# Sums by source handed from group to group on the matrix engine, with two groups of adding DMAs in flight

**Profile.** How to read it: one execution, slowest core, us unless ns; L and a number is a source line. 1 busy time by engine, 2 the same in 40 slices (tenths; PEclk the granted TensorE clock), 3 DMA queues, 4 the chain that set the end, 5 groups by cost and what they waited for, 6 DMA issues and landing times. The chain is left out here.

```text
span 5754.1 us, 108618 instructions
## 1 busy us (share of the span) xinstructions
PE 4054.2 (70%) x21192; PEld 3148.3 (55%) x21192; DVE 2875.9 (50%) x12684; ACT 3040.8 (53%) x7819; POOL 3056.2 (53%) x3081
## 2 busy tenths in 40 slices
PE   4555578899999899997888853332666965526666
PEld 3545567788888898994555532222332554413333
DVE  5666667645555677775666641111552553312222
ACT  4666679766666899984666630000013553314544
POOL 6666557644443555546777758887137045550000
PEclk8898899999999999996767665555899988759999
DMA  6655533455555455555555533333999754538887
GB/s 121 150 152 148 147 106 113 126 150 149 149 149 145 148 174 168 172 162 137 143 147 147 152 102 62 62 62 47 240 304 317 215 138 99 103 38 266 271 271 246
DMA packets 888954, 891.30 MB, mean 155 GB/s; under 512 B 102898, under 2 KB 754121, under 8 KB 888583
## 3 DMA queue, kind: packets, MB, share of 16 engines
q1 hardware_dynamic: 758695, 723.95, 41.2%
q0 software_dynamic: 129888, 163.79, 15.5%
HBM read 543.27 MB, written 349.34 MB: 155 GB/s over the span
## 5 line engine op out<-in xcount | busy, mean ns | idle before, releaser
L555 POOL TENSOR_TENSOR dO<-dX,b 128x256 f32<-128x256 f32 x391 | 286.0, 732 | 797.7 <-DMA xy_d<-dO 720.8
L678 PE MATMUL bank<-dT,w1r 128*128 128x256 f32 x1564 | 457.7, 418 | 250.6 <-ACT dhid L637 248.2
L827 ACT ACTIVATE M<-bank 1x129 f32<-1x129 f32 (+2 forms) x591 | 158.3, 268 | 785.7 <-PE bank L815 728.3
L1544 POOL DMA_INDIRECT xy_d<-AG,acc_x x198 | 308.6, 1558 | 383.7 <-ACT AG L1876 166.7
L1602 PE MATMUL bank<-YE,P 128*128 128x128 f32 x792 | 189.8, 429 | 441.8 <-DMA YE<-ye_d,rr 441.8
L678 PEld LDWEIGHTS bank<-dT,w1r 128*128 128x128 f32 x1564 | 282.2, 201 | 337.0 <-issue 285.4
L787 POOL DMA_INDIRECT G<-a_d,ss_i x396 | 382.3, 965 | 140.7 <-issue 91.7
L692 PE MATMUL bank<-w2lr,dhid 128*128 128x128 f32 x3128 | 436.2, 285 | 0.8 <-DVE dO L574 0.7
L692 PEld LDWEIGHTS bank<-w2lr,dhid 128*128 128x128 f32 x3128 | 420.5, 202 | 12.3 <-DVE dO L574 1.3
L1602 PEld LDWEIGHTS bank<-YE,P 128*128 128x128 f32 x792 | 171.1, 325 | 460.6 <-issue 332.8
L1988 DVE TENSOR_TENSOR x<-xyb,bank 128x512 f32<-128x512 f32 x196 | 134.7, 687 | 524.9 <-PE bank L2002 524.9
(11 more groups left out here) (213 smaller groups left out, 12250.5 us busy)
## 6 DMA issues: line engine op xcount, KB each, us to landing
xy_d<-dO SPq DMA_DIRECT2D x390, 256.0 KB
xyb<-xy_d SPq DMA_DIRECT2D x195, 512.0 KB
dX<-in_x_dram SPq DMA_DIRECT2D x390, 128.0 KB
ys<-xy_d SPq DMA_DIRECT2D x195, 256.0 KB
yb<-xy_d SPq DMA_DIRECT2D x195, 256.0 KB
out_dram<-x SPq DMA_DIRECT2D x195, 256.0 KB, 2.7
KQ<-keys_d SPq DMA_DIRECT2D x297, 128.0 KB
a_d<-OUT SPq DMA_DIRECT2D x198, 128.0 KB
```

The lines of the kernel that those rows point to most:

```text
L555: pool.tensor_tensor(dO[0:P, b, :, 0:F], dX[0:P, b, :, :], b2[0:P, :].unsqueeze(1).to_broadcast([P, J, F]), ALU.add) \
L678: last = pe.matmul(bank[1][:, m * W:m * W + J * P], w1r[:, m * 128:(m + 1) * 128], dT[:, b % 2, 0:J * P], start=True, stop=True)
L827: act.activation(M[0:1, nb, nj, 0:width], sums[0:1, j, 0:width], ACT.Copy).then_inc(carried.sem, 1)
L1544: pool.indirect_dma_start(xy_halves, bass.IndirectOffsetOnAxis(ap=index[:, t:t + 1], axis=0), AG[:, b, a, :], None, compute_op=ALU.add).th ...
```

**Old kernel.**

| | us |
|---|---|
| median of 3 runs | 5761.86 (5757.47 to 5771.38) |
| the profiled execution, its time | 5756.26 |
| the profiled execution, its span | 5754.1 |

**Computes.**

```python
h = relu(layernorm(x))                       # third layer
agg = segment_sum(h[dst], src, N)            # edges summed by source
h = (1.0 + eps) * h + agg
h = relu(batchnorm(h @ w1 + b1, gamma1, beta1))
h = relu(batchnorm(h @ w2 + b2, gamma2, beta2))
x = x + h
h = relu(layernorm(x))                       # fourth layer
v = h @ W
x = x + segment_sum(edge_weight[:, None] * v[dst], src, N)
```

**Modification.** The sum of a source that also occurs in the next group is no longer added to DRAM by its own group. A second comparison, `Q`, marks where the next group has the same source, and TensorE adds the row of `AG` into the next group's sum by nine more matmuls a group, in the y stage and in the x stage; only the last of a chain of groups adds the row (`later` is zero), the others go to the rows behind the table. So the adds of a group wait for those of the group two before, and there are twice as many rows behind the table. In the y stage the gathers go: the tiles of `ye_d` are loaded in order (`YC`), and TensorE spreads the row that closes a node's run over the run's edges (`R`, from the node keys `KD`). The closing row of a tile's last run, which may lie in a later tile, is put into the tile's first row ahead of the stage, by two gathers of 99 rows and one write (`TAILS`). The setup builds the masks for it.

```diff
@@ declarations
-    xy_d = dram("xy_d", [N + GT * 128, 2 * F])
+    xy_d = dram("xy_d", [N + 2 * GT * 128, 2 * F])
...
-        trash = sb("trash", [128, GT])
+        trash = sb("trash", [128, 2, GT])
+        key_q = sb("key_q", [128, T])
+        closes = sb("closes", [128, T])
+        rep_p = sb("rep_p", [128, T])
+        tail_i = sb("tail_i", [128, 2], i32)
@@ setup
...
+                    dve.tensor_copy(rows_f[:, 6], rows_f[:, 5]).then_inc(setup_c.sem, 1)
+                    done()
+                    dve.memset(rows_f[:, 6, :, 127:128], -3.0).then_inc(setup_c.sem, 1)
...
+                    dve.tensor_copy(key_q[:, :], bank[7][:, 0:T])
...
+                    dve.tensor_copy(closes[:, :], tmp2[:, :]).then_inc(setup_c.sem, 1)
+                    done()
+                    dve.memset(closes[0:1, :], 1.0)
...
+                    dve.wait_ge(setup_t.sem, 6)
+                    dve.tensor_copy(tail_i[0:TH, :], bank[3][0:TH, 127:256:128])
@@ the y stage (the old l2_dve, l2_pe and l2_act go)
         late_mem = ExitStack()
         KS = sb("KS", [128, UNROLL, GT, 128], fp32, late_mem)
-        YE = sb("YE", [128, UNROLL, GT, F], fp32, late_mem)
         P = sb("P", [128, 2, GT, GW], fp32, late_mem)
+        Q = sb("Q", [128, 2, GT, GT, 128], fp32, late_mem)
         AG = sb("AG", [128, UNROLL, GT, F], fp32, late_mem)
-        cnt = sb("cnt", [128, 2, GT], fp32, late_mem)
-        fresh = sb("fresh", [128, 2, GT], fp32, late_mem)
-        acc_ready = sig("acc_ready").open(1)
-        group_keys = keys_d[1].rearrange("(q j) c -> q j c", j=GT)
-        same_made.open(GT), sum_ps.open(1), sum_sb.open(1), gathered.open(GT), scattered.open(GT), msg_made.open(1)
+        group_keys = [keys_d[i].rearrange("(q j) c -> q j c", j=GT) for i in range(2)]
+        same_made.open(GT), sum_ps.open(1), sum_sb.open(1), scattered.open(GT), fetched.open(1), turned.open(1)
+        turned_sb.open(1), h_made.open(GT), h2_made.open(1), score_made.open(3), final_made.open(GT), stat_made.open(1)
+        keyed2 = fetched2.open(1)
 
         def load_group_keys(sp, s, b):
             if begun(s - UNROLL):
                 sp.wait_ge(same_made.sem, same_made.at(s - UNROLL))
                 sp.sem_inc(sp_fence, 1)
-            sp.dma_start(KS[:, b], group_keys[s].partition_broadcast(128)).then_inc(keyed.sem(b), 16)
+            if begun(s - UNROLL - 1):
+                sp.wait_ge(final_made.sem, final_made.at(s - UNROLL - 1))
+                sp.sem_inc(sp_fence, 1)
+            sp.dma_start(KS[:, b], group_keys[1][s].partition_broadcast(128)).then_inc(keyed.sem(b), 16)
 
         def add_rows(pool, s, b, index):
-            if begun(s - 1):
-                pool.wait_ge(scattered.sem(b - 1), scattered.at(s - 1, b - 1))
+            if begun(s - 2):
+                pool.wait_ge(scattered.sem(b - 2), scattered.at(s - 2, b - 2))
                 pool.sem_inc(pool_fence, 1)
             for a in range(GT):
                 t = GT * s + a
                 pool.indirect_dma_start(xy_halves, bass.IndirectOffsetOnAxis(ap=index[:, t:t + 1], axis=0),
                                         AG[:, b, a, :], None, compute_op=ALU.add).then_inc(scattered.sem(b), 16)
 
-        def l2_sp(sp):
-            def emit(k, r):
-                for s, b in steps_at(k, r, 0, NG):
-                    load_group_keys(sp, s, b)
-            return [emit]
-
-        def l2_pool(pool):
-            def emit(k, r):
-                for s, b in steps_at(k, r, 4, NG):
-                    pool.wait_ge(acc_ready.sem, acc_ready.at(s))
-                    pool.sem_inc(pool_fence, 1)
-                    pool.wait_ge(sum_sb.sem, sum_sb.at(s))
-                    pool.sem_inc(pool_fence, 1)
-                    add_rows(pool, s, b, acc_y)
-                for s, b in steps_at(k, r, 0, NG):
-                    if begun(s - UNROLL):
-                        pool.wait_ge(sum_ps.sem, sum_ps.at(s - UNROLL))
+        def next_keys(b, a=None):
+            n = (b + 1) % UNROLL
+            return KS[:, n, :, 1:128] if a is None else KS[:, n, a, 1:128]
+
+        with ExitStack() as ph:
+            KD = sb("KD", [128, UNROLL, GT, 128], fp32, ph)
+            YC = sb("YC", [128, UNROLL, GT, F], fp32, ph)
+            YE = sb("YE", [128, 4, GT, F], fp32, ph)
+            R = sb("R", [128, 2, GT, 128], fp32, ph)
+            TAILS = sb("TAILS", [TH, 2, F], fp32, ph)
+            cnt = sb("cnt", [128, 2, GT], fp32, ph)
+            later = sb("later", [128, 2, GT], fp32, ph)
+            fresh = sb("fresh", [128, 2, GT], fp32, ph)
+            ye_tiles = by_tiles(ye_d)
+            tail_rows = ye_d.rearrange("(h i p) f -> i h p f", h=2, p=128)[:, :, 0, :]
+            tail_in, tail_out = sig("tail_in"), sig("tail_out")
+
+            def l2_sp(sp):
+                def emit(k, r):
+                    for s, b in steps_at(k, r, 0, NG):
+                        load_group_keys(sp, s, b)
+                        if begun(s - UNROLL):
+                            sp.wait_ge(h_made.sem, h_made.at(s - UNROLL))
+                            sp.sem_inc(sp_fence, 1)
+                        sp.dma_start(KD[:, b], group_keys[0][s].partition_broadcast(128)).then_inc(keyed2.sem(b), 16)
+                        if begun(s - UNROLL):
+                            sp.wait_ge(turned.sem, turned.at(s - UNROLL))
+                            sp.sem_inc(sp_fence, 1)
+                        elif s == 0:
+                            sp.wait_ge(tail_out.sem, 16)
+                            sp.sem_inc(sp_fence, 1)
+                        sp.dma_start(YC[:, b], ye_tiles[s]).then_inc(fetched.sem(b), 16)
+                return [emit]
+
+            def l2_pool(pool):
+
+                for i in range(2):
+                    pool.indirect_dma_start(TAILS[:, i, :], None, ye_d,
+                                            bass.IndirectOffsetOnAxis(ap=tail_i[0:TH, i:i + 1], axis=0)) \
+                        .then_inc(tail_in.sem, 16)
+                pool.wait_ge(tail_in.sem, 32)
+                pool.dma_start(tail_rows, TAILS[:, :, :]).then_inc(tail_out.sem, 16)
+
+                def emit(k, r):
+                    for s, b in steps_at(k, r, 8, NG):
+                        pool.wait_ge(score_made.sem, score_made.at(s))
                         pool.sem_inc(pool_fence, 1)
-                    for a in range(GT):
-                        t = GT * s + a
-                        pool.indirect_dma_start(YE[:, b, a, :], None, ye_d,
-                                                bass.IndirectOffsetOnAxis(ap=rr[:, t:t + 1], axis=0)) \
-                            .then_inc(gathered.sem(b), 16)
-            return [emit]
-
...
+                        pool.wait_ge(sum_sb.sem, sum_sb.at(s))
+                        pool.sem_inc(pool_fence, 1)
+                        add_rows(pool, s, b, acc_y)
+                return [emit]
+
+            def l2_dve(dve):
+                dve.memset(Q[:, :, :, :, 0:1], 0.0)
+
+                def emit(k, r):
+                    for s, b in steps_at(k, r, 2, NG):
+                        dve.wait_ge(keyed2.sem(b), keyed2.at(s, b))
+                        if begun(s - 2):
+                            dve.wait_ge(turned.sem, turned.at(s - 2))
+                        for a in range(GT):
+                            dve.tensor_scalar(R[:, b % 2, a, :], KD[:, b, a, :], key_q[:, bass.ds(GT * s + a, 1)],
+                                              closes[:, bass.ds(GT * s + a, 1)], ALU.is_equal, ALU.mult) \
+                                .then_inc(h_made.sem, 1)
+                    for s, b in steps_at(k, r, 3, NG):
+                        dve.wait_ge(keyed.sem(b), keyed.at(s, b))
+                        if begun(s - 2):
+                            dve.wait_ge(sum_ps.sem, sum_ps.at(s - 2))
+                        for a in range(GT):
+                            dve.scalar_tensor_tensor(
+                                out=P[:, b % 2, a, 0:(a + 1) * 128],
+                                in0=KS[:, b, 0:a + 1, :].rearrange("p a c -> p (a c)"),
+                                scalar=skey_p[:, bass.ds(GT * s + a, 1)],
+                                in1=before[:, GT - 1 - a:GT, :].rearrange("p a c -> p (a c)"), op0=ALU.is_equal,
+                                op1=ALU.mult, accum_out=cnt[:, b % 2, a:a + 1]).then_inc(same_made.sem, 1)
+                        dve.wait_ge(same_made.sem, same_made.at(s))
+                        dve.tensor_scalar(rep_p[:, bass.ds(GT * s, GT)], cnt[:, b % 2, :], 1.0, None, ALU.is_equal) \
+                            .then_inc(h2_made.sem, 1)
+                    for s, b in steps_at(k, r, 4, NG):
+                        last_group = isinstance(s, int) and s == NG - 1
+                        dve.wait_ge(h2_made.sem, h2_made.at(s))
+                        if last_group:
+                            dve.memset(later[:, b % 2, :], 0.0).then_inc(final_made.sem, GT)
+                        else:
```

(143 more changed lines are left out.)

**Estimate beforehand.** GpSimd's indirect DMAs bound both stages before; afterwards its adds bound y and a recurrence bounds x. From 5762 us, less 235 in y and 70 in x, plus 10, about 5470 us, 8 in 10 between 5400 and 5570.

**Effect.** New time over old: 0.9372, so faster.

The kernel after takes 5394.1 us, median of 4 runs (5388.59 to 5402.98), beside 5759.66 us for the kernel before (median of 4): 366 us faster, just below the stated range of 5400 to 5570 us. The ratio on record is 0.9372, 95% interval 0.9359 to 0.9385; the two medians alone divide to 0.9365.

What follows compares the result with a forecast made beforehand.

Steps and rivals of the forecast that it cites:

- The y stage was forecast well: y stage: without the 198 gathers, GpSimd's adds at 5.8 us a group become the floor; 640 falls to about 405 us.
- VectorE, estimated at 5.1 us a group: y stage: VectorE's comparisons take an estimated 5.1 us a group, under GpSimd's 5.8.
- TensorE, at 5.0: y stage: 36 matmul instructions a group in place of 12 take 5.0 us at the x stage's faster rate, under GpSimd's 5.8.
- the price of the hand-over in x: x stage: 18 more matmul instructions a group at 0.83/6 us each add 2.5 us.
- a recurrence takes its place: x stage: the wait for older adds goes; 4.0 us from copy to w3's end, 2.5 of matmuls and a signal make 6.8.
- a signal: x stage: a signal completes the 6.8 us a group, beside 4.0 us up to w3's end and 2.5 of added matmuls.
- The 7.8 us a group of x before: x stage of the kernel before: a group takes 7.8 us, read from one AG copy to the next.
- the 524 us that the forecast gave the stage: x stage of the kernel before: its whole length, taken as 524 us.
- its forecast of 70: x stage: going to 6.8 us a group is worth about 70 us of the stage's 524.
- Ten microseconds that were added: Whole kernel: the sum adds 10 us, of which only setup's growth of some 4 us is named.
- a longer setup: Setup, ahead of the stages: it grows by some 4 us.
- The way to a slower kernel, a clock that stays low: TensorE waits on ScalarE, clock stays low: y gains only some 35 us, x takes 10.5 a group, about 5900 us; slower 0.05.

**Why the direction was right and the size was not.**

The forecast was 5470 us, 5400 to 5570; the kernel took 5394.1 us, 0.9372 of the time before (0.9359 to 0.9385).

**The main cause.** GpSimd's indirect DMAs set both stages, and the change took from them the two things that they spent time on: issuing gathers in the y stage, and waiting in the x stage for the group before to land. That wait, of 2.4 us and more in most groups, took 165 us of x (61 waits), as in the kernel before at the first add of two neighbouring groups:

```profile
4913.55 1.55 POOL L1544 DMA_INDIRECT xy_d<-AG,acc_x  x1 [2.69 <-DMA xy_d<-AG,acc_x]
...
4921.42 1.55 POOL L1544 DMA_INDIRECT xy_d<-AG,acc_x  x1 [2.60 <-DMA xy_d<-AG,acc_x]
```

In y a group went from 9.49 to 5.84 us, which is three adds at 1.64 us and 0.30 of issue; in x from 8.01 to 6.10 us. With the wait for the group before put back alone, the kernel took 5680.4 us, so two groups in flight are worth 288 us of the 364 in the span, 156 in y and 131 in x. With the gathers put back alone it took 5626.6 us, and nothing of y's gain was left (649.6 us beside 645.6).

**The two parts need each other in y.** What y loses when one group in flight is put back (156 us) and when the gathers are put back (235 us) adds up to more than y's 231. As long as GpSimd issues three gathers between the adds of two groups (3.9 us), the adds land meanwhile, and a second group in flight gains nothing. Once the gathers are gone and only one group is in flight, each group waits 2.55 us for the landing, and y gains only 75 us (645.6 to 570.8). The handing on by matmul is what lets two groups be in flight. The Trainium skill, page "Perfetto Trace Analysis", section "DMA Instruction — SWDGE (GPSIMD)", says that the profiled end of a GpSimd DMA is the end of its descriptor generation, not of the transfer. The trace agrees: with one group in flight the bars of the adds last 1.56 us, and after the last of them GpSimd still waited 2.55 us for the landing.

**The y stage was forecast well.** It was to go from 640 to about 405 us by GpSimd's own adds, and went from 645.6 to 415.0. VectorE, estimated at 5.1 us a group, and TensorE, at 5.0, stayed under GpSimd: they were busy 77 and 78 us of 100 where GpSimd was busy 84 and had 0.30 us of issue ahead of each DMA, which fills the rest.

**The step that failed: the price of the hand-over in x,** the nine matmuls by which a group's sums go on into the next. The prediction named the right mechanism, that the wait for older adds goes and a recurrence takes its place (ScalarE's copy of a group's sums, M and the P matmuls of a later group, the w3 and hand-over matmuls, the next copy), but set 6.8 us a group where 6.10 were measured. To the 4.0 us from the copy to the end of the w3 matmuls it added 18 more matmul instructions and a signal. It priced the instructions at 0.83 us for six, 0.138 each, and so at 2.5 us. But bars of 2, 6 and 12 such instructions last 0.39, 0.83 and 1.50 us, which is 0.11 us each and 0.17 us once, and in a longer run of matmuls the 0.17 is not paid again. With the hand-over issued twice a group took 8.08 us, 1.98 more for 18 instructions, 0.11 each. That is 0.5 us a group, 33 us over 65 groups. The other 0.2 us is the signal between the engines: 0.3 was allowed for it, and 6.10 - 4.0 - 1.98 leaves 0.1; in one group of the kernel after the last bar ends at 4512.88 us and the copy starts at 4513.00. The Trainium skill, page "Perfetto Trace Analysis", section "Identifying the Most-Contended Engine", says that the matmul busy share does not tell well how close TensorE is to its limit, because pipelined matmuls look smaller in the trace. The trace agrees that bars mislead, but the other way: a bar of six lasts 0.83 us where six more instructions cost 0.67 (1.50 less 0.83).

**A smaller miss: one interval for a stage.** The 7.8 us a group of x before came from two neighbouring copies. Over the whole stage it was 8.01 us, which is 13 us more to gain; the 524 us that the forecast gave the stage are 7.9 us a group already. The two misses, 0.7 and 0.2 us in 65 groups, are 58 us, against the 54 by which the x stage beat its forecast of 70 (1.0 us in 65 groups would be 65).

**Ten microseconds that were added.** The sum of the forecast added 10 us, and named only 4 of them, for a longer setup. The work up to the y stage ended at 3404.6 us instead of 3404.0. With the same setup it ended between 3404.4 and 3410.1 us in the three kernels that change only the adds or the hand-over, so one execution of each does not show whether the setup grew by 4 us. The passes over y, forecast unchanged, took 7.9 us less, which is open. In the span the change was 69 us more than forecast: 54 in the x stage, 9 here, 8 in the passes over y and 2 in the last pass, less 4 in y. The x stage alone would have left the time at about 5416 us; with the others it fell below 5400.

**The way to a slower kernel, a clock that stays low, did not come.** The granted clock rose from 0.55 (mostly the lower of its two levels, 1.2 and 2.4 GHz) to 0.93 (mostly the upper) over the y stage and from 0.78 to 0.99 over the x stage, as TensorE got 36 instructions a group instead of 12 in y and 38 instead of 20 in x. In x the clock is not where the gain came from: with one group in flight it was 0.89, and a group took 8.12 us, no less than the 8.01 us at 0.78. What the kernel after would take at the low clock is not shown.

**What sets the stages now.** In y it is GpSimd's issue. In x it is the recurrence, 0.4 us a group above GpSimd's floor: with the hand-over matmuls left out a group took 5.70 us, and GpSimd issued without a gap. A large part of the recurrence is order of issue: 3.3 us pass from the start of the copy to the first w3 matmul (4506.77 to 4510.04 us in one group), and behind the copy's 0.49 us they hold M and the P matmuls of the group two further on, which the next group's sum does not need. No run here moved them.

**What to carry to other kernels.**

Price added matmuls that follow others by the step from bar start to bar start, or by the difference of two bars of different length, not by a bar's length over its count. Where an engine both issues DMAs and waits for earlier ones to land, the other work that it issues hides the wait: taking that work away, or the wait, can bring little alone and much together, so forecast both from the bound that comes next. Read a stage's period over the whole stage.

**What the runs showed that was not expected.**

The first pass over y, which the change does not touch, got shorter: from its first load to the first load of the second pass it took 188.8 us before and 180.1 after. A stretch in its second half, kernel before and kernel after (busy us of PE, PEld, DVE, ACT and POOL, then granted clock, DMA share, GB/s):

```profile
4140.00:4238.00 98.00, 67.67 (x416) 43.41 (x416) 72.47 (x104) 0.00 (x0) 0.00 (x0) 1.00 0.99 278
```

```profile
3910.00:3999.00 89.00, 63.88 (x392) 41.00 (x392) 68.32 (x98) 0.00 (x0) 0.00 (x0) 1.00 0.98 289
```

The clock is 1.00 in both and the DMA engines' busy share is 0.99 and 0.98, yet they moved 278 and 289 GB/s. With one group in flight the pass took 179.5 us, with the gathers back 184.8, without the hand-over in x 179.3, with it twice 178.9. In the second half of the pass the kernel with the gathers back moved 277 GB/s, the other three 289 or 290: the slower rate goes with the gathers in the y stage ahead of the pass. Why it does, and with it the 9 us, is open; no run here shows it.
